# A recurrent layer with a gated MLP on 8 cores: wider steps and other waits in the down-projection stage

## What was changed

In phase 6 the epilogue runs once for a block of 128 x 1024 instead of once for each 512 columns, and ScalarE copies the `w_down` sum from PSUM to SBUF. The tensors `h` and `x` of a block come in one load each instead of two, and the output goes in one store. The waits change too: TensorE waits for both weight halves before the first matmul of a block, and the mark that GpSimd waits for before it loads either half for the next block is now that of the last `w_down` matmul of the block, for both halves.

```diff
-    t6a = arF(112, 512)
-    t6b_ = [arF(114, 512), arF(116, 512)]
-    t6g = arF(118, 512)
+    t6a = arF(112, TS)
+    t6b = arF(116, TS)
...
-    p6x = [arF(132, 512), arF(134, 512)]
-    p6h = [arF(136, 512), arF(138, 512)]
+    p6x = arF(132, TS)
+    p6h = arF(136, TS)
...
             if d >= 1:
-                wait("sync", sV, mk_ep[2 * d - 1])
...
+                wait("sync", sV, mk_ep[d - 1])
+                wait("sync", sS, mk_gsil[d - 1])
+            mk_h = dma("sync", sH[0], p6h,
+                       hsp[d * 128:(d + 1) * 128, c0:c0 + TS])
+            mk_x = dma("sync", sX[0], p6x,
+                       xT[d * 128:(d + 1) * 128, c0:c0 + TS])
             for q in range(2):
...
                 if idx >= 4:
-                    wait("tensor", sV, mk_ep[idx - 4])
+                    wait("tensor", sS, mk_evd.get(idx - 4))
                 if q == 0:
                     wait("tensor", sDn[0], mk_w0)
-                for j in range(22):
-                    mk_half[(d, q, 0)] = mm(
-                        ps[bankd][:, :], dring[0][:, j * 128:(j + 1) * 128],
-                        ff_pl[j][:, q * 512:(q + 1) * 512], j == 0, False,
-                        inc=sT if j == 21 else None)
-                if q == 0:
                     wait("tensor", sDn[1], mk_w1)
                 for j in range(22):
-                    mk_half[(d, q, 1)] = mm(
-                        ps[bankd][:, :], dring[1][:, j * 128:(j + 1) * 128],
-                        ff_pl[22 + j][:, q * 512:(q + 1) * 512], False, j == 21,
-                        inc=sT if j == 21 else None)
+                    mm(ps[bankd][:, :], dring[0][:, j * 128:(j + 1) * 128],
+                       ff_pl[j][:, q * 512:(q + 1) * 512], j == 0, False)
+                for j in range(22):
+                    mm(ps[bankd][:, :], dring[1][:, j * 128:(j + 1) * 128],
+                       ff_pl[22 + j][:, q * 512:(q + 1) * 512], False, j == 21,
+                       inc=sT if j == 21 else None)
+                mk_half[(d, q, 0)] = mk_half[(d, q, 1)] = sT.v
...
+                wait("tensor", sV, mk_ep.get(d - 2))
...
+                wait("scalar", sT, mk_grp[idx])
+                if q == 0 and d >= 1:
+                    wait("scalar", sV, mk_ep.get(d - 1))
+                    wait("scalar", sOut[(d - 1) % 2], sOut[(d - 1) % 2].v)
+                mk_evd[idx] = act(t6b[:, q * 512:(q + 1) * 512], ps[bankd][:, :],
+                                  AF.Identity, inc=sS)
+            cc = c0
+            wait("vector", sT, mk_grp[2 * d + 1])
+            wait("vector", sX[0], mk_x)
+            wait("vector", sH[0], mk_h)
+            wait("vector", sS, mk_evd[2 * d + 1])
+            wait("vector", sOut[d % 2], sOut[d % 2].v)
+            tt("vector", t6a, p6x, m_bc[:, cc:cc + TS], AL.subtract)
+            tt("vector", t6a, t6a, r_bc[:, cc:cc + TS], AL.mult)
+            tt("vector", t6b, t6b, p6h, AL.add)
+            mk_sel = sel(p6h, mask_bc[:, cc:cc + TS], t6b, t6a, inc=sV)
+            wait("scalar", sV, mk_sel)
+            mk_gsil[d] = act(p6h, p6h, AF.Silu, inc=sS)
+            wait("vector", sS, mk_gsil[d])
+            for q in range(2):
+                stt("vector", t6b[:, q * 512:(q + 1) * 512],
+                    t6a[:, q * 512:(q + 1) * 512], vp[:, d:d + 1],
+                    ps[4 + (2 * d + q) % 4][:, :], AL.mult, AL.add)
+            tt("vector", t6b, t6b, p6h, AL.mult)
+            mk_ep[d] = tt("vector", t6b, t6b, p6x, AL.add, inc=sV)
+            wait("sync", sV, mk_ep[d])
+            dma("sync", sOut[d % 2], out_d[d * 128:(d + 1) * 128, cc:cc + TS],
+                t6b)
```

More of the change, by code:

```diff
@@ L831, in phase6 @@
         mk_ep = {}
-        mk_g = {}
+        mk_evd = {}
         mk_gsil = {}
```

## The computation

```python
xn = layernorm(x)                        # over the 2048 features
s  = lru(xn)                             # complex linear recurrence, 256 states; y = C_re H_re - C_im H_im + D * xn
h  = xn + (rmsnorm(xn) @ wv + bv) @ wo
m  = (silu(rmsnorm(h) @ w_gate) * (rmsnorm(h) @ w_up)) @ w_down    # 5632 hidden
g  = silu(where(sigmoid(xn . w_router + b) > 0.5, h + m, xn))
out = x + s * g
```

## Baseline

| what | value |
|---|---|
| time, median of 2 runs | 3776.15 us (3622.19 and 3930.11) |
| the profiled execution's own time | 3624.75 us |
| its span, slowest core | 3623.2 us |
| spans of the 8 cores | 3585.9 to 3623.2 us |
| TensorE matmul busy | 2674.1 us, 74% |
| VectorE busy | 1152.4 us, 32% |
| ScalarE busy | 382.2 us, 11% |
| TensorE idle before matmuls, ended by loads of `w_down` | 180.8 us |
| chain that ended last | PE 57%, DMA 19% (loads of `w_down` 9%), VectorE 13% |

### Profiler output for the unedited kernel

How to read it: one execution, slowest core, us unless ns; L and a number is a source line. 1 busy time by engine, 2 the same in 40 slices (tenths; PEclk the granted TensorE clock), 3 DMA queues, 4 the chain that set the end, 5 groups by cost and what they waited for, 6 DMA issues and landing times.

```text
span 3623.2 us, 31331 instructions; the slowest of 8 cores (3585.9 to 3623.2 us)
## 1 busy us (share of the span) xinstructions
PE 2674.1 (74%) x11517; PEld 1147.8 (32%) x11744; DVE 1152.4 (32%) x1489; ACT 382.2 (11%) x459; POOL 363.3 (10%) x311
## 2 busy tenths in 40 slices
PE   5321334378929999997888855793899999878887
PEld 1000111133414444443333322331444444333333
DVE  1556466571530000112333442044000000233433
ACT  2121000121120000000000012112000000000000
POOL 0000000011101111111100100110111111100110
PEclk8666667689969999998888877996999999999988
DMA  6141333557858787886887764686878777687676
GB/s 174 35 149 72 128 101 110 143 66 93 128 123 81 73 78 76 76 78 78 115 115 106 110 125 75 72 121 141 82 72 80 75 77 78 80 109 113 100 109 98
DMA packets 736953, 354.76 MB, mean 98 GB/s; under 512 B 683530, under 2 KB 685594, under 8 KB 732061
## 3 DMA queue, kind: packets, MB, share of 16 engines
q0 software_dynamic: 679728, 178.28, 50.5%
q1 hardware_dynamic: 57074, 174.46, 16.0%
HBM read 497.34 MB, written 33.61 MB: 147 GB/s over the span
## 4 chain that ended last, share of the span: by engine, by line
PE 57%; DMA 19%; DVE 13%; issue 5%; ACT 2%; PEld 2%; DVEq 1%; PEldq 1%; POOL 0%; ACTq 0%; SPq 0%; POOLq 0%
PE ps L154 57%; DMA arena<-down_p 9%; DVE arena L158 5%; DMA arena<-xT 2%; ACT arena L175 2%; DMA arena<-wv_p 2%; DVE arena L178 2%; DMA arena<-xNB 2%; PEld ps L154 2%; DVE arena L162 1%; DMA arena<-wo_p 1%; DMA arena<-up_p 1%; DMA hspill<-arena 1%; DVE arena L170 1%; DVE small L158 1%
## 5 line engine op out<-in xcount | busy, mean ns | idle before, releaser
L154 PE MATMUL ps<-arena 128*128 128x512 bf16 x11037 | 2538.5, 389 | 640.9 <-DMA arena<-down_p 180.8
L154 PEld LDWEIGHTS ps<-arena 128*128 128x128 bf16 x11264 | 1115.8, 100 | 2062.7 <-issue 818.7
L158 DVE TENSOR_TENSOR arena<-arena,ps 128x512 bf16<-128x512 f32 (+1 forms) x304 | 209.2, 688 | 1272.6 <-ACT arena L175 1118.4
L158 DVE TENSOR_TENSOR arena<-arena,m_bc 128x512 f32<-128x512 f32 (+1 forms) x128 | 122.7, 959 | 731.9 <-PE ps L154 455.4
L175 ACT ACTIVATE arena<-arena 128x512 f32<-128x512 f32 (+4 forms) x135 | 146.9, 1088 | 1414.8 <-DVE arena L182 884.5
L175 ACT ACTIVATE arena<-ps 128x512 f32<-128x512 f32 x176 | 105.2, 598 | 1095.6 <-PE ps L154 1083.0
L148 POOL DMA_DIRECT2D arena<-gate_p x88 | 100.7, 1144 | 1130.9 <-PE ps L154 989.3
L158 DVE TENSOR_TENSOR arena<-arena 128x512 f32<-128x512 f32 (+8 forms) x227 | 187.5, 826 | 53.3 <-DMA hspill<-arena 22.2
L154 PE MATMUL ps<-arena,ones_bf 128*1 128x512 bf16 x256 | 70.9, 400 | 138.7 <-DVE arena L178 120.7
L148 POOL DMA_DIRECT2D arena<-down_p x64 | 86.0, 1345 | 771.2 <-PE ps L154 771.2
L178 DVE CAST arena<-arena 128x1024 bf16<-128x1024 f32 (+1 forms) x96 | 83.7, 872 | 221.6 <-PE ps L154 99.3
(11 more groups left out here) (49 smaller groups left out, 378.6 us busy)
## 6 DMA issues: line engine op xcount, KB each, us to landing
arena<-xT SPq DMA_DIRECT2D x96, 512.0 KB, 5.5
arena<-gate_p POOLq DMA_DIRECT2D x88, 512.0 KB, 7.3
arena<-up_p POOLq DMA_DIRECT2D x88, 512.0 KB, 9.2
arena<-down_p POOLq DMA_DIRECT2D x64, 704.0 KB, 9.4
arena<-xT SPq DMA_DIRECT2D x16, 1024.0 KB, 6.7
arena<-xNB SPq DMA_DIRECT2D x16, 1024.0 KB, 10.6
arena<-xNB SPq DMA_DIRECT2D x32, 512.0 KB, 5.4
arena<-wv_p POOLq DMA_DIRECT2D x32, 512.0 KB, 6.7
```

What stands on the lines that cost most here:

```text
L154: E.matmul(o, l, r, start=a, stop=b), inc=inc)
L158: E.tensor_tensor(o, a, b, al), inc=inc)
```

## A guess before measuring

Phase 6 was taken as bound by TensorE and, between blocks, the first weight half's load. 3624 + 360 (reloads) + 15 (first blocks) + 11 (last epilogues) gave about 4010 us; predicted 4005 us, range 3945 to 4075 us.

## Timing with the edit

New time over old: 1.0603, so slower.

The changed kernel takes 3834.25 us in the median of 11 runs against 3620.56 us for the kernel before; the ratio is 1.0603 with a 95% interval of 1.0576 to 1.0630. In some executions of every kernel here the cores of one die had a lower granted clock and took longer, as in the 3930.11 us known ahead of the prediction; the ratios, and the times of the kernels under Experiments, leave these out. The forecast had the direction, but its 4005 us and the low end of its range, 3945 us, are too high: the loss is about 214 us, not 384 us.

A forecast was written before the change was run, and what follows sets the result against it.

The forecast's parts named there:

- what bounds the stage: Phase 6: TensorE and the first weight half's load bound it; wider epilogue and moved PSUM copy take nothing off the path.
- the restart: Phase 6 matmuls after a wait: longer idle should not slow them; 40 took 10.67 us after 22.37 us idle.
- the transfer time of a load: Weight reloads in phase 6: one load fills all DMA engines for 7.5 us, two for 15.1 us.
- What a load needs on top: Weight loads in phase 6: alone, one lands in 9.4 us, about 1.9 us above its transfer.
- The other case that the prediction weighed: Phase 6 reloads: both overlap, land within 9.4 us, adding 102 us; near 3680 us; chance of within 2% 0.02.
- one us for the store and the next h and x loads: Near a phase 6 block's end, these share DMA engines with the weight pair, which lands 1 us later.
- The small terms: Phase 6, beside the 360 us for reloads: first blocks 2 x 7.5 us, last epilogues 2 x 5.5 us.
- The first blocks of the two halves: First phase 6 block of each token half now waits for the second weight load too: 2 x 7.5 us.
- The last epilogue: End of phase 6 in each token half: 6.7 us gets nearly twice as long, 2 x 5.5 us.

## Looking back

### Why the prediction was right in direction and too high in size

**The main cause is the two weight waits.** The change reloads the first half of a block's `w_down` weights only after the block's last `w_down` matmul, 4.7 us later than before, and makes TensorE wait for both halves ahead of a block. With these two edits alone, and the old epilogue, the kernel took 3838 us, 1.0619 times before, where the full change measured 1.0603. With the full change and only these two put back it took 0.9920 times before. Alone, the late reload cost 1.0267 and the wait for both halves 1.0403. TensorE's waits for these loads went from 180.8 to 407.7 us over the span, and its idle time between two blocks from 5.32 to 11.68 us.

**Right: what bounds the stage.** The forecast said that VectorE and ScalarE are off the path, so that the wide epilogue and the moved PSUM copy take nothing off it. With both new waits and the old epilogue the kernel took 1.0619 times before (1.0558 to 1.0681), with the wide epilogue 1.0603.

**Right: the restart.** A longer idle time should not slow the matmuls behind it. It didn't: the 96 matmuls of a block took 22.57 us after 4.50 us of idle before (the trace holds 94 of them), and 22.54 us after 11.68 us. The granted clock of the first 4 us is 0.54 to 0.61 of full in both kernels, mostly the 1.2 GHz level, and 1.00 behind it. The windows view (length, PE busy and count, clock, DMA share, GB/s), first of before, then of the changed kernel:

```profile
3395.20:3399.20 4.00, 3.96 (x12) 0.61 1.46 172
3423.10:3427.10 4.00, 3.96 (x11) 0.54 1.45 205
```

```profile
3586.40:3590.40 4.00, 4.00 (x11) 0.55 0.52 173
3620.70:3624.70 4.00, 3.99 (x11) 0.57 0.49 181
```

**Wrong: the transfer time of a load, "one load fills them for 7.5 us and two for 15.1 us".** This term of the sum was twice too large. It took 53.9% of 56 us for four loads as the time for which the DMA engines were filled. The view adds up the time of packets that are in flight together: the same kernel shows a DMA share of 1.46 in the first row above, and the changed kernel 132.9% for one queue. Counted by bytes, the pair is 1.44 MB and moved at 179 to 186 GB/s in most slices of its stretch, so about 1.44 MB / 183 GB/s = 7.9 us for two loads, 4 us for one. What a load needs on top was put too low, at 1.9 us, from 9.4 us for a load "alone", though a store or a second load ran beside each of those; the first load of a pair landed in 7.9 us, 3.9 us above its 4 us of transfer. 3.9 + 7.9 gives 11.8 us for the pair, and TensorE resumed after 12.0 us, where the sum had 17.0 us and 1 us for shared engines. The idle time is therefore 11.68 us and not 17.4 us, 6.4 us more than before and not 12 us; over 30 reloads that is 191 us instead of 360. The other case that the prediction weighed, both loads in after 9.4 us, was 2.6 us too low, nearer than the forecast's 18.0 us, which was 6 us too high. The Trainium skill says in "Perfetto Trace Analysis", section "Identifying the Most-Contended Engine", that occupancy misleads for DMA because there are 16 engines, and to use HBM utilization instead. This case's 132.9% beside 1.44 MB in 11 us agrees that the share misleads; here it does so because the times of overlapping packets are added up.

**Wrong: one us for the store and the next h and x loads.** They were expected to run into the pair. The 1024-wide epilogue ends after 11.5 us (3609.98 to 3621.45), the pair is in at 3620.7, and the store goes out at 3621.52: they miss each other. With the old epilogue and both new waits the loads of h and x are issued at 3616.65, during the pair, and TensorE resumes 12.8 us after the pair's issue instead of 12.0.

**The small terms.** The first blocks of the two halves were to add 7.5 us each; they added 5.26 us (29.57 against 24.31 us of idle) and 3.25 us (25.62 against 22.37 us), as a load costs about 4 us of transfer. The last epilogue was to add 5.5 us each: from its first VectorE instruction to the end it took 9.5 us before (3613.72 to 3623.2) and takes 14.4 us now (3814.91 to 3829.3), 4.9 us more. With the values of these rows, and the same epilogue in the first half, the sum is 3621 + 191 + 8.5 + 9.8 = 3830 us; 3834 us were measured. With the means of all blocks, 27.4 and 27.6 us before and 34.8 and 34.2 us now, 30 reloads cost 211 us and the sum is 3850 us.

**What the wide epilogue gives when the waits are kept.** It removes the store that the kernel before issued 1.9 us after the first weight load. Holding back that store alone, with the narrow epilogue, gave 0.9923 (0.9903 to 0.9944), as much as the wide epilogue with the old waits, 0.9920. So the store is enough in size, but the traces don't show that it is the same gain. The first load of a block landed after 9.1 and 9.6 us before (means of the two halves of the tokens), 8.6 and 8.2 us with the store held, and 8.7 and 9.0 us with the wide epilogue (8.6 and 8.3 us when it was measured first). Nothing but the two weight loads was in flight on that core then, so what slowed them is open. A part of both gains is clock: with the store held 6 of the 30 reloads were followed by a restart at full clock, with the wide epilogue 4, and before 1, and each saves 1.5 us of a block's matmuls (21.0 against 22.57 us).

### What to carry to other kernels

With one buffer for each weight half, the mark that frees it should be that of the last instruction that reads that half, and a wait should stand in front of the first instruction that needs the data: merging two marks and two waits into one cost 6% here, in a change that was about another engine. Price a pair of transfers by bytes and by the GB/s of a stretch in which they run alone, plus what a load needs on top (3.9 us here), not by the sum of their packets' times. Wider instructions won nothing by themselves on engines that wait for the one that sets the pace; with the old waits kept, 0.8% came with them, as much as one store held back gave.

### What the runs showed of the hardware

- In the second half of the tokens of the changed kernel the first load of a pair of 704 KB landed in 7.6 to 8.0 us behind the first block, and the second, issued 1.3 us later, about 10.5 us after its own issue. Before, with a store of 256 KB issued about 1.9 us later, the first load took 8.6 to 10.7 us there. With that store held back it was 7.6 to 9.3 us. With the wide epilogue and the old waits, where its core moved nothing else beside it but the second load, it still took 7.8 to 11.2 us; what slowed it isn't shown. The Trainium skill says in "DMA: Bandwidth & Descriptors", section "Queues, rings and completion order", that an engine switches between its queues packet by packet; a load that is slowed by a store from another queue agrees with it.
- All packets of these loads are under 512 B, 5664 for 1.44 MB, about 254 B each, and two loads together reach 183 GB/s. The Trainium skill says in the same page's section "Specifications" that a transfer under 512 B doesn't reach line rate; no run here changed the packet size.
- How long TensorE was idle doesn't alone decide how it restarts. With the store held back, 22 matmuls after 3.20 us of idle took 4.91 us, at a granted clock of 1.00 (2.4 GHz). After 3.24 us, with the wide epilogue and the old waits, 22 took 6.27 us, and the first 4 us had a granted clock of 0.65. A restart after 3.69 us was at full clock, in the kernel before (first row), and one after 2.43 us was slow, granted clock 0.57 in its first 4 us, with the wide epilogue and the old waits (second row):

```profile
3230.80 4.91 PE L154 MATMUL ps<-arena 128*128 128x512 bf16 x21 [3.69 <-DMA arena<-down_p]
```

```profile
2014.41 22.57 PE L154 MATMUL ps<-arena 128*128 128x512 bf16 x96 [2.43 <-DMA arena<-down_p]
```

The windows view of the kernel with the held store:

```profile
3424.60:3429.60 5.00, 4.91 (x22) 1.00 1.37 141
```
